# Two heads on the two halves of TensorE's rows in both window attentions of an eight-sequence transformer

**Trace summary.** One profiled execution on the slowest core, in us unless ns is written; L12 is line 12 of the kernel. 1 busy time (PEld: TensorE's weight loads), 2 busy tenths in 40 slices (PEclk: granted clock), 3 DMA queues, 4 the chain that ended last, 5 costly groups with the idle time before them and its releaser, 6 DMA issues. The chain is left out here.

```text
span 2152.9 us, 42219 instructions
## 1 busy us (share of the span) xinstructions
PE 1550.3 (72%) x11456; PEld 917.3 (43%) x11472; DVE 1149.8 (53%) x3365; ACT 873.4 (41%) x1849; POOL 894.5 (42%) x1434
## 2 busy tenths in 40 slices
PE   3964899999787227876167999988598796029774
PEld 1332455555333014544034666644365463025543
DVE  5555777777546691110646777737587404771110
ACT  2534566666544142111153666646254232043110
POOL 3532344444244036877014555530244010047775
PEclk9977999999898658888588999977799898559887
DMA  1007011111002002333262111105332002003333
GB/s 50 0 5 264 25 38 38 38 42 33 1 10 66 13 1 67 60 60 45 55 234 54 46 45 51 47 2 183 99 115 73 10 0 79 0 28 63 60 60 65
DMA packets 131099, 119.73 MB, mean 56 GB/s; under 512 B 16499, under 2 KB 118264, under 8 KB 130986
## 3 DMA queue, kind: packets, MB, share of 16 engines
q1 hardware_dynamic: 108490, 102.00, 15.2%
q0 software_dynamic: 22528, 16.79, 5.8%
HBM read 63.31 MB, written 56.62 MB: 56 GB/s over the span
## 5 line engine op out<-in xcount | busy, mean ns | idle before, releaser
L1575 DVE TENSOR_REDUCE attw_minus_max<-attw_banks 128x1 f32<-128x384 f32 (+1 forms) x512 | 222.3, 485 | 68.6 <-PE attw_banks L1387 62.3
L1540 ACT ACTIVATE attw_weights<-attw_banks 128x384 f32<-128x384 f32 (+1 forms) x512 | 196.1, 435 | 92.3 <-PE attw_banks L1403 92.1
L1347 POOL TENSOR_SCALAR_AFFINE_SELECT attw_weights<-attw_weights 128x256 f32<-128x256 f32 x384 | 149.8, 406 | 191.0 <-ACT attw_weights L1540 190.3
L1575 DVE TENSOR_REDUCE two_minus_max<-two_banks 128x2 f32<-128x512 f32 (+1 forms) x256 | 154.7, 622 | 80.4 <-PE two_banks L1387 72.2
L1347 POOL TENSOR_SCALAR_AFFINE_SELECT two_weights<-two_weights 128x512 f32<-128x512 f32 x224 | 137.3, 634 | 140.0 <-ACT two_weights L1540 140.0
L1381 PE MATMUL attw_banks<-attw_k_rows,attw_q_rows 112*128 112x384 bf16 (+1 forms) x512 | 156.4, 306 | 37.4 <-DMA attw_k_rows<-k_stack 32.1
L1540 ACT ACTIVATE two_weights<-two_banks 128x512 f32<-128x512 f32 (+1 forms) x256 | 138.2, 541 | 88.1 <-PE two_banks L1403 87.2
L1403 PE MATMUL attw_banks<-attw_q_rows,attw_k_rows 118*128 118x384 bf16 (+1 forms) x512 | 154.2, 305 | 7.5 <-DMA attw_q_rows<-attw_max_rows 4.5
L1381 PE MATMUL two_banks<-two_k_rows,two_q_rows 112*128 112x256 bf16 (+1 forms) x512 | 93.3, 264 | 24.9 <-DMA two_k_rows<-k_stack 23.6
L846 POOL DMA_INDIRECT acc_rows<-ffn1m_y,ffn1m_ids_added x64 | 100.3, 1567 | 21.9 <-issue 19.4
L846 POOL DMA_INDIRECT acc_rows<-ffn0m_y,ffn0m_ids_added x64 | 100.0, 1562 | 22.0 <-issue 19.1
(11 more groups left out here) (532 smaller groups left out, 3693.7 us busy)
## 6 DMA issues: line engine op xcount, KB each, us to landing
two_q_rows<-q_stack SPq DMA_DIRECT2D x128, 96.0 KB, 2.2
two_k_rows<-k_stack SPq DMA_DIRECT2D x128, 96.0 KB, 2.3
attw_q_rows<-q_stack SPq DMA_DIRECT2D x64, 96.0 KB, 2.2
attw_k_rows<-k_stack SPq DMA_DIRECT2D x64, 96.0 KB, 2.2
q_stack<-two_parts SPq DMA_DIRECT2D x16, 384.0 KB, 2.6
k_stack<-two_parts SPq DMA_DIRECT2D x16, 384.0 KB, 3.0
acc_rows<-all_x SPq DMA_DIRECT2D x2, 2048.0 KB, 9.3
ffn0m_w<-in_F SPq DMA_DIRECT2D x16, 256.0 KB, 3.1
```

Source lines behind the costliest of these rows:

```text
L1347: ins = pool.affine_select(out=o, in_=o, compare_op=ALU.is_ge, fill=0.0, base=base, pattern=[[0, per2], [over_q, P]], channel_multiplier=o ...
L1540: act.activation(pt[:, (g * U2 + n) % NB, hh * per1 * w:(hh + 1) * per1 * w] .rearrange("p (h w) -> p h w", w=w), src, ACT.Exp, scale=SCAL ...
L1575: dve.tensor_reduce(nmax[:, g % 2, i, at:at + per1], ps[:, (g * U1 + n) % 3, :].rearrange("p (m w) -> p m w", w=W)[:, :, 0:w], AXX, ALU.ma ...
```

**Old kernel.**

| | before |
|---|---|
| median of 3 timed runs | 2161.95 us (2154.03 to 2162.73) |
| span of the profiled execution, first to last instruction | 2152.9 us |
| busy in that span | TensorE matmul 72%, VectorE 53%, ScalarE 41%, GpSimd 42% |
| mean granted clock of TensorE | 0.849 of full speed |
| both-ways attention, exponentials | start from 230.7 us to 561.8 us |
| maxima of the both-ways attention (VectorE) | 512 instructions, 485 ns mean |
| maxima of the causal attention (VectorE) | 256 instructions, 622 ns mean |
| mask matmuls of the both-ways attention | 2 x 384 instructions, 222 and 221 ns mean |

**Computes.**

```python
def _L0_attn_ref(x, Wq, Wk, Wv, Wo):          # looks both ways
    ...
    attn = jnp.einsum('bhqd,bhkd->bhqk', q, k) * SCALE
    idx = jnp.arange(S)
    band = jnp.abs(idx[:, None] - idx[None, :]) <= WINDOW
    attn = jnp.where(band[None, None], attn, -jnp.inf)
    attn = jax.nn.softmax(attn, axis=-1)
    out = jnp.einsum('bhqk,bhkd->bhqd', attn, v)
    ...
def _swa(xn, Wqkv, bqkv, Wp, bp):              # causal: blocks of W = 128 queries, 2 * W keys
    ...
    scores = jnp.einsum('bhnre,bhnse->bhnrs', qb, kc) / np.float32(np.sqrt(E))
    band = (s >= r + 1) & (s <= r + W)
    ...
    attn = jax.nn.softmax(scores, axis=-1)
    ...
x = x + 0.5 * _L0_ffn_ref(_layernorm(x, axis=-1), ...)
x = x + _L0_attn_ref(_layernorm(x, axis=-1), ...)
x = x + 0.5 * _L0_ffn_ref(_layernorm(x, axis=-1), ...)
x = x + 0.5 * _L1_ffn_ref(_layernorm(x, axis=-1), ...)
x = x + _L1_attn_ref(_layernorm(x, axis=-1), ...)   # _swa and a linear attention
x = x + 0.5 * _L1_ffn_ref(_layernorm(x, axis=-1), ...)
```

**Change tried.** Both calls of `window_attention` get a new layout and order. The keys' tile loses its rows of zeros: head half `hh` lies on rows 64 * hh to 64 * hh + 47 for queries and keys, the maxima's rows behind it, and each score matmul contracts over 48 or 51 rows that begin at row 0 or row 64. Pass one makes the two halves as a pair, in two of four banks; VectorE takes the maxima of both banks in one instruction. Where a query block has keys on every side it wants, pass one is cut in pieces of 32 queries, each with just the 288 (both ways) or 160 (causal) keys that those queries reach, written with a tile position; the masks shrink to two strips of 32 columns (new constants, made once by 24 small GpSimd copies). Pass two has two banks, one for each half. The split of the maxima moves from VectorE to GpSimd and stands after the first masking of the group; the turn of the maxima moves from step 0 to step 2 (of 8) or step 1 (of 4). The zeroing of the query and key tiles goes, the hardware loops over sequences are unrolled, and every wait of the shared transpose bank is on its last reader.

```diff
--- before.py
+++ after.py
@@ -131,6 +131,13 @@
                         step(pool.affine_select(out=C[name][:, k, :], in_=C["zero_bf"][:, :], compare_op=ALU.is_ge,
                                                 fill=-1e30, base=base, pattern=[[pat, P]],
                                                 channel_multiplier=mul))
+
+                for name, first, last, heads in (("edge_both", "col_ge", "col_le", 1), ("edge_causal", "col_gt", "col_le", 2)):
+                    for r in range(0, P, 32):
+                        own = slice(r, r + 32)
+                        for m in range(heads):
+                            step(pool.tensor_copy(C[name][own, m, 0, :], C[first][own, 0, own]))
...
-    def uses_since(j, n):
-
-        return 3 if j >= 3 else j + n - max(i for i in range(n) if i % 3 == j)
+    MAX_ROW = ROWS
+    BOTH = (0, 64)
...
-    AHEAD = NB // RU
     LAG = 3 if RU == 2 else 2
-    AT_MAX, AT_SUMS = 0, (4 if RU == 2 else 2)
+    AT_MAX, AT_SUMS = (2, 4) if RU == 2 else (1, 2)
     AT_SEQ, AT_OUT = (5, 7) if RU == 2 else (3, 3)
     AT_KEEP = 2 if RU == 2 else 1
+    REACH = 160 if causal else 288
...
-    if causal:
-        units1 = [(i, [(hh, 0), (hh, 1)]) for i in range(4) for hh in range(2)]
-        units2 = [(k, [(0, 0), (0, 1), (1, 0), (1, 1)]) for k in range(4)]
-    else:
-        units1 = [(i, [(hh, pr)]) for i in range(4) for pr in range(2) for hh in range(2)]
-        units2 = [(k, [(0, pr), (1, pr)]) for k in range(4) for pr in range(2)]
+        skewed = (False, True, True, False)
+
+
+    pairs1 = [(i, (0, 1)) for i in range(4)] if causal else [(i, (pr,)) for i in range(4) for pr in range(2)]
+    pairs2 = [(k, (0, 1)) for k in range(4)] if causal else [(k, (pr,)) for k in range(4) for pr in range(2)]
+    edge = C["edge_causal" if causal else "edge_both"]
...
         ps = st.banks()
-        qs = st.sb("q_rows", [P, 4, 1, 2, SEQ], BF16)
-        ks = st.sb("k_rows", [P, 4, 2, 2, SEQ], BF16)
-        ones = st.sb("ones", [3, 2 * SEQ], BF16)
+        qs = st.sb("q_rows", [P, 4, 2, SEQ], BF16)
+        ks = st.sb("k_rows", [P, 4, 2, SEQ], BF16)
+        ones = st.sb("ones", [3, 8 * SEQ], BF16)
...
             def _(sp):
-                sp.sem_inc(s_mrow, 1)
                 def load(b, g):
                     for stack, dst in ((q_stack, qs), (k_stack, ks)):
                         for hh in range(2):
-                            src = stack[bass.ds(b, 1), 8 * hh + 2 * g:8 * hh + 2 * g + 2, :, :]
-                            sp.dma_start(dst[64 * hh:64 * hh + ROWS, g, hh if dst is ks else 0, :, :],
-                                         src.rearrange("a h r n -> r (a h) n")).then_inc(s_load[g], 16)
-
-                def max_rows(q, g, first=False):
+                            src = stack[b, 8 * hh + 2 * g:8 * hh + 2 * g + 2, :, :]
+                            sp.dma_start(dst[BOTH[hh]:BOTH[hh] + ROWS, g, :, :],
+                                         src.rearrange("h r n -> r h n")).then_inc(s_load[g], 16)
...
-                        sp.dma_start(qs[MAX_ROW + 3 * hh:MAX_ROW + 3 * hh + 3, g, 0, prl, :],
-                                     nrow[3 * hl:3 * hl + 3, g % 2, :]).then_inc(s_mrow, 16)
-                    sp.wait_ge(s_mrow, 1 + q * 64 + 64)
...
-                sp.wait_ge(s_ones, 4)
+                        sp.dma_start(qs[BOTH[hh] + MAX_ROW:BOTH[hh] + MAX_ROW + 3, q % 4, prl, :],
+                                     nrow[3 * hl:3 * hl + 3, q % 2, :]).then_inc(s_mrow, 16)
+                    sp.wait_ge(s_mrow, q * 64 + 64)
...
+                sp.wait_ge(s_ones, 1)
                 for hh in range(2):
-                    sp.dma_start(ks[MAX_ROW + 3 * hh:MAX_ROW + 3 * hh + 3, :, hh, :, :]
-                                 .rearrange("r g p n -> r g (p n)"), spread(ones[:, :], 4, 1))\
-                        .then_inc(s_one_rows, 16)
-                max_rows(0, 0)
-                with sp.Fori(0, nb - 1) as b:
-                    body(b, False)
-                body(nb - 1, True)
+                    sp.dma_start(ks[BOTH[hh] + MAX_ROW:BOTH[hh] + MAX_ROW + 3, :, :, :].rearrange("r g p n -> r (g p n)"),
+                                 ones[:, :]).then_inc(s_one_rows, 16)
+                max_rows(0)
+                for q in range(NQ):
+                    if q + 1 < NQ:
+                        max_rows(q + 1)
+                    if q + 4 < NQ:
+                        sp.wait_ge(s_p2, (q + 1) * U2 * 2)
+                        load(q // 4 + 1, q % 4)
 
             @block.gpsimd
             def _(pool):
                 pool.memset(ones[:, :], 1.0).then_inc(s_ones, 1)
-                pool.memset(ks[:, 0:2, :, :, :], 0.0).then_inc(s_ones, 1)
                 pool.memset(vs[:, :, :, :, :], 0.0).then_inc(s_vz, 1)
 
...
+                def split(q):
+
+                    step = Chain(pool, s_chain, q * 3)
+                    m, r, part = nmax[:, q % 2, :, :], nrest[:, q % 2, :, :], nparts[:, q % 2, :, :, :]
+                    pool.wait_ge(s_max, (q + 1) * U1 // 2)
+                    if q >= 2:
+                        pool.wait_ge(s_nt, q - 1)
+                    step(pool.tensor_copy(part[:, :, :, 0], m))
+                    step(pool.tensor_tensor(r, m, part[:, :, :, 0], ALU.subtract))
+                    step(pool.tensor_copy(part[:, :, :, 1], r))
+                    pool.tensor_tensor(part[:, :, :, 2], r, part[:, :, :, 1], ALU.subtract).then_inc(s_split, 1)
 
...
+                split(0)
+                pool.wait_ge(s_vz, 1)
+                for q in range(2):
+                    copy_values(q)
+                for q in range(NQ):
+                    if q + 2 < NQ:
+
+                        if q >= 2:
+                            pool.wait_ge(s_pv, (q - 1) * 4)
+                        copy_values(q + 2)
...
-                for g in (1, 2, 3):
-                    group(nb - 1, g)
+                        select(q, n)
...
-                def pass1(b, q, g, n):
...
+                def pass1(q, m):
+
+                    i, prls = pairs1[m]
+                    g = q % 4
+                    if m == 0:
+                        pe.wait_ge(s_load[g], (q // 4 + 1) * 64)
+                    u = q * U1 // 2 + m
+                    if u >= 2:
+                        pe.wait_ge(s_max, u - 1)
+                    banks = [ps[:, 2 * (u % 2) + hh, :] for hh in range(2)]
+                    k0, k1 = keys[i][0][0], keys[i][-1][0] + 1
+                    for j, prl in enumerate(prls):
+                        if skewed[i]:
+                            for c in range(0, P, 32):
+                                for hh in range(2):
+                                    rows = slice(BOTH[hh], BOTH[hh] + ROWS)
+                                    pe.matmul(banks[hh][c:c + 32, j * W:j * W + REACH],
+                                              qs[rows, g, prl, i * P + c:i * P + c + 32],
+                                              ks[rows, g, prl, i * P + c - P:i * P + c - P + REACH],
+                                              start=(j == 0), stop=False, skip_group_check=True,
+                                              tile_position=(BOTH[hh], c))
+                        else:
+                            for hh in range(2):
+                                rows = slice(BOTH[hh], BOTH[hh] + ROWS)
+                                pe.matmul(banks[hh][:, j * W:j * W + (k1 - k0) * P],
+                                          qs[rows, g, prl, i * P:(i + 1) * P], ks[rows, g, prl, k0 * P:k1 * P],
+                                          start=(j == 0), stop=False, skip_group_check=True)
+                    for hh in range(2):
+                        if skewed[i]:
+                            o = banks[hh].rearrange("p (m x s) -> p m x s", m=per1, x=2)[:, :, :, 0:32]
+                            mm = pe.matmul(o, C["ident_bf"][:, :], edge[:, :, :, :], start=False, stop=False,
+                                           skip_group_check=True)
+                        else:
+                            for k, mask in keys[i]:
+                                if mask:
+                                    o = banks[hh].rearrange("p (m w) -> p m w", w=W)\
+                                        [:, :, (k - k0) * P:(k - k0 + 1) * P]
+                                    mm = pe.matmul(o, C["ident_bf"][:, :], C[mask][:, 0:per1, :], start=False,
+                                                   stop=False, skip_group_check=True)
+                    mm.then_inc(s_p1, 1)
...
+                def pass2(q, n, between):
+                    k, prls = pairs2[n]
+                    g = q % 4
...
-                    j = (g * U2 + n) * 2 + hh
-                    used = (q * U2 + n) * 2 + hh + 1 - uses_since(j, 8 * U2)
-                    if not (isinstance(q, int) and used <= 0):
-                        pe.wait_ge(s_exp, used)
+                    v = (q * U2 + n) * 2
                     i0, w = queries[k][0][0], len(queries[k]) * P
```

(149 more changed lines are left out.)

203 lines of the change are left out of this document (56 added, 147 removed).

**Predicted.** The prediction took in-order TensorE, coupled by waits to VectorE and ScalarE, to pace the both-ways stage, and a late maxima row to set the causal one. Sum: 2162 - 48 - 30 - 6 = 2078 us, range 2000 to 2130.

**Effect.** New time over old: 1.1022, so slower.

The kernel takes 2383.16 us (2368.28 to 2393.89) against 2161.34 us before: the ratio is 1.1022, 95% interval 1.0969 to 1.1075. It is 10% slower, by 222 us.

The account below looks back on a forecast made before the run.

Parts of the forecast that it names:

- The stage is paced by TensorE, coupled to VectorE and ScalarE.: Both-ways stage: in-order TensorE, 48.5 of 50 us busy, sets the pace; its waits for VectorE and ScalarE couple all three.
- The maxima get cheaper.: VectorE, both-ways stage: sixteen maxima, 7.8 us a group, become four of 576 and four of 512 columns, estimated 5.6 us.
- The 32-wide pieces overlap.: TensorE: 32-wide tiles should overlap like the values' tiles, whose 288 matmuls of 498 ns fill 30.7 us, nearly five at once.
- The rival that was named: Pass one's tiles don't overlap; TensorE grows 1.9 us a group both ways, 0.9 causal, ending at 2250 us; slower: chance 0.08.
- The clock stays as it is.: Both stages: unwritten assumption that the changed work keeps TensorE's clock at 1.00; the sum has no term for it.
- 8.8 us a group both ways, down from 10.3.: Both-ways stage: less VectorE work and overlapping TensorE tiles give 8.8 us a group, minus 48 us for 32 groups.
- 7.7 us a group in the causal stage, down from 8.6, set by the late row of the maxima.: Causal stage: maxima turned a step later, four DMA issues taking 2.75 us; about 7.7 us a group, minus 30 us.
- The zeroing saved at the starts (9 us), less the constants (3 us), is 6 us.: Both stage starts: dropped zeroing gives some 9 us, new constants cost about 3, so minus 6 us in the sum.

**Why the prediction was wrong.**

**The main cause.** The kernel is 222 us slower because TensorE ran both attention stages mostly at 1.2 instead of 2.4 GHz: 291.5 of 451.9 us in the both-ways stage and all 377.8 us of the causal one, where before each had 6.8 us at half clock. With the contraction over 112 and 118 rows put back, and everything else of the change kept, the stages had the full clock for all but 11.8 and 21.1 us, took 352.1 and 288.6 us, and the kernel 2191.04 us, 192 us less. The rows put back hold zeros in the keys, and the clock came back all the same. That this goes through the clock and not through the rows' own work shows in two ways. In a stretch of the both-ways stage where the changed kernel did have the clock at 1.00, a group took 11.1 us, against 11.0 with the rows put back: at the same clock the halved rows cost next to nothing. And useless work was added to the changed kernel. In the causal stage, two useless matmuls of 512 columns over all 128 rows before each pair brought the clock back to 1.00 and the stage from 377.8 to 339.1 us; the same two over 64 rows left it at 0.50, and it took 480.5 us. In the both-ways stage the clock was at 0.50 throughout with one such full-row matmul a pair (657.7 us) and at 1.00 for all but 5.7 us with three (511.1 us). So more work took less time twice. But three were still slower there than none (451.9 us, 160.4 of them at the full clock), and with one the clock was lower than with none. Each kernel with added work ran once, and the both-ways stage changes its clock under the same code, so what they show rests on the causal stage, which the unchanged kernel ran at the half clock from end to end.

**It takes both parts.** Halved rows with whole blocks of 128 queries had the full clock for all but 60.9 and 26.5 us of the stages in the shortest execution (2243.75 us in the median); pieces of 32 queries with full rows for all but 11.8 and 21.1 us (2191.04 us); full rows with whole blocks for all but 3.4 and 5.4 us (2200.03 us). So the halved rows alone cost 44 us, the pieces alone nothing (they gained 9 us), and only the two together, fewer rows and fewer columns, lost the clock for most of the stages. TensorE was not idle by the profile: it was busy 50.00 of 50 us at clock 0.50. The Trainium skill says in "TensorE: Matmul & The Clock Gate", Part 1, that the clock is set by how busy the array has been recently, with 1.2 GHz as the default that activity releases. The trace agrees with the two levels (0.50 and 1.00) and, in the causal stage, with work lifting the clock. It also shows that being busy in the profile was not enough here (50.00 of 50 us at 0.50), and that at equal columns work over half the rows did not lift the clock. Whether it is the rows times the columns, or something else that both parts reduce, no run here separates.

**The steps of the prediction, one by one.**

- *The stage is paced by TensorE, coupled to VectorE and ScalarE.* The pace of TensorE did decide, and more than was meant: at the half clock it was busy all the time, and VectorE fell from 35 to 15 busy us in 50 of the causal stage.
- *The maxima get cheaper.* Right: 5.6 us a group was estimated (the prediction's own 1.03 ns a column and 155 ns give 5.7), and 758 and 692 ns each make 5.8 us, against 7.8 before. No run shows that it bought anything by itself: VectorE now stands idle before its maxima for about as long as they take, waiting for TensorE (48.1 and 62.8 us, against 60.6 and 56.7 busy).
- *The 32-wide pieces overlap.* Right: eight of them took 0.32 us, where the mean of one is 0.29. The rival that was named, that they don't overlap and cost 1.9 us a group, did not happen. What was left out is what surrounds them: a change from one kind of tile to another left a gap of some 0.12 us (pieces of 0.12 us of stream, and the next mask 0.24 us after their start), and the new order has such changes several times a step. The Trainium skill says in "TensorEngine Tiling (Array Packing)", Key Properties, that changing the tiling mode drains TensorE. The trace agrees: the gap is there after the pieces, and not where whole blocks over 112 rows stand before masks over 128. Still, with full rows the both-ways stage took the same with pieces and with whole blocks, 352 and 353 us, so the gaps do not explain the loss.
- *The clock stays as it is.* This was never written down and was the step that failed: every duration was taken from rows at clock 1.00, and the sum was worked out as if the changed work would be granted the same clock. In one execution the both-ways stage ran parts at 1.00, where a group took 11.1 us and ScalarE did 80 instructions in 50 us, and parts at 0.50, where it did 54; the values' matmuls of 384 columns, which the change left alone, took 498 ns there and 847 ns here.
- *8.8 us a group both ways, down from 10.3.* Failed without the clock too. At the full clock the groups took 11.0 to 11.1 us. Two banks for pass two instead of three, put alone into the kernel before, made that stage 39 us longer (331.1 to 370.2 us). The prediction saw that ScalarE could not be kept full with two banks but took a gain of 1.5 us a group from VectorE and TensorE all the same; it gave the third bank no price, and 39 us is most of the 48 us that it expected to gain there.
- *7.7 us a group in the causal stage, down from 8.6, set by the late row of the maxima.* Failed too. Its 8.6 is the distance of two groups; over the whole stage of the kernel before a group took 8.4 us, so 7.7 would have saved 23 us and not 30. At the full clock and with full rows the group took 9.0 us. The late row is there: TensorE waited 1.0 us a group for GpSimd's split and 1.1 us for the DMAs of the row. The prediction counted the DMAs but not that the split, moved to GpSimd, stands behind a masking there. That these waits make the stage longer is read from them and was not tested. The third bank plays no part here: without it the causal stage of the kernel before took 270.2 us, against 269.5 with it.
- *The zeroing saved at the starts (9 us), less the constants (3 us), is 6 us.* It had the right sign but was too small, and no row was given for either figure. Outside the two stages the span was 16 us shorter, and with the rows and the zeroing put back it was 15 us longer again (1551.2 against 1536.6 us).

**The sum as it was.** 192 us for the halved rows where pieces are there too (2383.16 less 2191.04), and some 30 us for what remains in the kernel with full rows and pieces (2191.04 against 2159.43 us for the kernel before, timed beside it); in the profiled executions its two stages are 21 and 19 us longer than before. In another order the shares are others: with the pieces put back to whole blocks alone, the kernel after gained 139 us.

**What to carry to other kernels.**

Before a tuned TensorE stage is given smaller matmuls, over fewer rows or fewer columns, the clock belongs in the sum: if the new work doesn't keep the full clock, every matmul of the stage takes longer, also those that were not touched (847 against 498 ns for one that multiplies the values). Price a PSUM bank before taking it away: it is cheap to try in the old kernel with one index changed, and here it was 39 us in one stage and 1 us in the other. Work moved to an idler engine may not be free if it stands behind other work there and a chain of waits runs through it; here TensorE waited 1.0 us a group for it.

**What the runs showed of the hardware that was not expected.**

- TensorE can be busy by the profile for 50.00 of 50 us and stay at clock 0.50, here through a stage of 377.8 us with score matmuls over 48 or 51 rows.
- The same score matmuls over 112 or 118 rows, the added ones holding zeros in the keys, had the full clock for all but 21.1 of 288.6 us.
- At the same columns, fillers over 128 rows lifted the clock to 1.00 and fillers over 64 rows did not (339.1 against 480.5 us for the stage).
- A stage can be faster with useless matmuls than without: 339.1 against 377.8 us in the causal stage. In the both-ways stage they cost more than they gave, 511.1 us and more against 451.9 us.
- Under the same code of the both-ways stage of the kernel after the clock was 0.50 from 198 to 379 us, 1.00 to 478 us, then 0.50, 1.00 and 0.50 again. The times of the kernel after spread over 26 us (2368.28 to 2393.89), those of the kernel before over 9.
- A group of eight pieces (two row halves, four column strips) took 0.32 us for 288 columns each at the full clock; a change from such pieces to matmuls over 128 rows left a gap of some 0.12 us, an estimate from the starts of the two.
